# Attention and whitening: theta and phi projected in four passes a tile, a new step table, and y summed by an accumulating DMA

**Profiler page.** The page is one execution under the profiler, slowest core; times in us unless marked ns, Lnnn a source line. Parts: engine busy times, 40 slices in busy tenths (PEclk is TensorE's granted clock), DMA queues, the critical chain, the costliest instruction groups (busy, mean ns, idle before and its releaser), DMA issues. The chain is left out here.

```text
span 2709.4 us, 35436 instructions
## 1 busy us (share of the span) xinstructions
PE 2553.2 (94%) x10883; PEld 1837.4 (68%) x10883; DVE 1920.3 (71%) x2505; ACT 1756.6 (65%) x3091; POOL 1471.1 (54%) x1032
## 2 busy tenths in 40 slices
PE   5999999999999999999999999999999995899998
PEld 3666666666666666666666666666666663688887
DVE  7677777777777777777777777777777653566665
ACT  5667676767666676767667677676767660355555
POOL 3566666666666666666666666666656661111111
PEclk8999999999999999999999999999999996899999
DMA  2323233332323232323232323232322223699995
GB/s 83 109 86 96 91 94 94 90 98 75 110 73 103 84 102 86 102 86 102 86 102 86 102 79 108 79 97 83 101 78 79 78 71 140 220 358 355 356 356 216
DMA packets 167875, 338.18 MB, mean 125 GB/s; under 512 B 85280, under 2 KB 85664, under 8 KB 167712
## 3 DMA queue, kind: packets, MB, share of 16 engines
q1 hardware_dynamic: 149280, 269.09, 32.0%
q0 software_dynamic: 18432, 67.12, 6.1%
HBM read 201.66 MB, written 134.22 MB: 124 GB/s over the span
## 5 line engine op out<-in xcount | busy, mean ns | idle before, releaser
L588 ACT ACTIVATE dump<-ps_scores,neg_max 128x1024 bf16<-128x1024 f32 x512 | 570.2, 1114 | 402.0 <-DVE neg_max L689 399.3
L511 PE MATMUL ps_oy<-e_val,g_val 128*128 128x512 f32 x1536 | 786.1, 593 | 0.0
L596 ACT ACTIVATE e_val<-ps_st 128x512 f32<-128x512 f32 x1024 | 589.5, 597 | 261.3 <-PE ps_st L488 257.2
L689 DVE TENSOR_REDUCE neg_max<-ps_scores 128x1 fp32r<-128x1024 f32 x512 | 623.8, 1219 | 64.7 <-PE ps_scores L451 61.8
L451 PE MATMUL ps_scores<-phi,theta 96*128 96x512 f32 x1024 | 526.9, 596 | 6.2 <-ACT dump L588 6.2
L488 PE MATMUL ps_st<-theta,phi 97*128 97x512 f32 x1024 | 450.2, 440 | 52.8 <-ACT e_val L596 48.8
L796 POOL TENSOR_TENSOR x_lo<-x_raw,x_hi 128x1024 fp32r<-128x1024 f32 x126 | 300.2, 2383 | 318.0 <-ACT x_hi L557 318.0
L819 POOL TENSOR_TENSOR y_split<-y_val,y_split 128x1024 fp32r<-128x1024 f32 x127 | 304.3, 2396 | 224.1 <-DVE y_split L738 224.1
L451 PEld LDWEIGHTS ps_scores<-phi,theta 96*128 96x128 f32 x1024 | 195.7, 192 | 253.4 <-issue 234.6
L806 POOL TENSOR_TENSOR e_lo<-e_val,e_hi 128x512 fp32r<-128x512 f32 x256 | 341.4, 1333 | 20.5
L488 PEld LDWEIGHTS ps_st<-theta,phi 97*128 97x128 f32 x1024 | 192.5, 188 | 180.1 <-ACT e_val L596 116.8
(11 more groups left out here) (174 smaller groups left out, 4671.5 us busy)
## 6 DMA issues: line engine op xcount, KB each, us to landing
x_raw<-in_xT SPq DMA_DIRECT2D x128, 512.0 KB, 3.6
x_nat<-in_xN SPq DMA_DIRECT2D x128, 512.0 KB, 5.6
y_spill<-y_val SPq DMA_DIRECT2D x127, 512.0 KB, 2.9
theta<-y_spill SPq DMA_DIRECT2D x64, 512.0 KB, 6.3
y_split<-y_spill SPq DMA_DIRECT2D x64, 512.0 KB, 6.4
out<-y_val POOLq DMA_DIRECT2D x64, 512.0 KB, 6.1
out<-x_nat POOLq DMA_DIRECT2D x64, 512.0 KB, 6.1
theta<-neg_max SPq DMA_DIRECT2D x512, 0.5 KB, 3.2
```

The lines of the kernel that those rows point to most:

```text
L511: pe.matmul(acc, g_val[:, u, b, :], e_val[:, q % RING, :], start=first, stop=last).then_inc(s_av, 1)
L588: act.activation(dump[:, k % 2, :], half_of("chunk", k), ACT.Exp, bias=neg_max[:, t % TURNS, j:j + 1].bitcast(F32), accum_out=total[:, t % ...
L596: act.activation(e_val[:, q % RING, :], ps_st[:, q % 2, :], ACT.Exp).then_inc(s_e, 1)
L689: dve.tensor_reduce(neg_max[:, t % TURNS, j:j + 1], half_of("chunk", k), AX.X, ALU.max, negate=True).then_inc(s_max, 1)
```

**Starting point.**

| what | value |
|---|---|
| time, median of 3 runs | 2711.21 us |
| the profiled execution's own time | 2711.1 us |
| its span in the trace | 2709.4 us |
| mean granted TensorE clock | 0.981 |
| busy: PE / PEld | 2553.2 us (94%) / 1837.4 us (68%) |
| busy: DVE / ACT / POOL | 1920.3 us (71%) / 1756.6 us (65%) / 1471.1 us (54%) |
| DMA moved | 338.18 MB, mean 125 GB/s |

**Task.**

```python
def _L0_conv_ref(x, w_theta, w_phi, w_g, w_out, sigma):      # C = 256, Ca = 32, Cg = 128
    theta = jnp.einsum('bhwc,cd->bhwd', x, w_theta).reshape(B, H * W, -1)
    phi = _maxpool2x2(jnp.einsum('bhwc,cd->bhwd', x, w_phi)).reshape(B, H // 2 * (W // 2), -1)
    attn = jax.nn.softmax(jnp.einsum('bnd,bmd->bnm', theta, phi), axis=-1)
    g = _maxpool2x2(jnp.einsum('bhwc,cd->bhwd', x, w_g)).reshape(B, H // 2 * (W // 2), -1)
    attn_g = jnp.einsum('bnm,bmd->bnd', attn, g).reshape(B, H, W, -1)
    return sigma * jnp.einsum('bhwd,dc->bhwc', attn_g, w_out) + x

def _L1_conv_ref(x, gamma, beta):
    f = x_flat - mean                                        # c x n, n = 65536
    ff = (1 - EPS) * (f @ f.T / (n - 1)) + EPS * eye(c)
    inv_sqrt = solve_triangular(cholesky(ff, lower=True), eye(c), lower=True)
    return (inv_sqrt @ f) * gamma + beta
```

**Patch.**

- theta and phi: one weight tile `w_tp` of 128 columns holds theta hi, phi hi, theta lo and phi lo, 32 columns each. Both x_hi halves go through all 128 columns, both x_lo halves through the 64 hi columns alone: four passes a tile, where there were six. Partitions 64 to 127 of the result hold the part that the lo weights make; ScalarE copies them out of PSUM (`rest_tp`), VectorE adds them to partitions 0 to 63 into `tp_val` (`sum_tp`), and the PSUM half is free after that and `pool_g`. Rounding, maximum over windows and rests then read SBUF, three steps later (`STACK_STEPS`).
- the further copies of theta hi and phi hi on other partitions are made by two DMAs a tile, not by ScalarE.
- `sum_y` is an accumulating DMA from GpSimd's queue instead of a GpSimd addition.
- sigma is multiplied into w_out once at the start, and the `scale` step of each tile is gone.
- the step table: last moments of an image at step 61 instead of 57; `split_x` five steps after a projection instead of two; `split_y` at block 7 on VectorE and at block 0 of the next but one tile on GpSimd (5 and 5 before); `split_g` in two parts; loads of x later; `maximum` first in VectorE's step.

```diff
-    MOMENT_STEPS = (13, 29, 45, 57)
+    MOMENT_STEPS = (13, 29, 45, 61)
+    STACK_STEPS = (4, 10, 14, 20, 24, 30, 34, 40)
+    XHI_STEPS = (6, 12, 16, 22, 26, 34, 36, 42)
...
+                dve.tensor_scalar(w_o[:, :], w_o[:, :], sig[:, 0:1], None, ALU.mult).then_inc(s_wscaled, 1)
+                pairs = [(raw[:, :, :], w_tp[:, :, k * DA:(k + 1) * DA], w_tp[:, :, (k + 2) * DA:(k + 3) * DA])
+                         for k, raw in enumerate((w_t, w_p))]
...
+            project_at = {step: k for step, kind, k in items if kind == "project"}
+
+            def projected(q, steps, later=0):
+
+                image, step = divmod(q - later, STEPS)
+                if step not in steps:
+                    return None
+                return project_at.get(image * STEPS + PROJ_STEPS[steps.index(step)])
...
+                    def second_phi(k):
+                        buf, place = which(k)
+                        cols = slice(place * P, (place + 1) * P)
+                        sp.wait_ge(s_phihi, k + 1)
+                        sp.dma_start(phi[DA:2 * DA, buf, cols].bitcast(F32),
+                                     phi[0:DA, buf, cols].bitcast(F32)).then_inc(s_copied[buf], 16)
+
+                    def third_theta(k):
+                        buf, place = which(k)
+                        cols = slice(place * NT, (place + 1) * NT)
+                        sp.wait_ge(s_th_hi, k + 1)
+                        sp.dma_start(theta[2 * DA:3 * DA, buf, cols].bitcast(F32),
+                                     theta[0:DA, buf, cols].bitcast(F32)).then_inc(s_copied[buf], 16)
...
                         elif kind == "project":
-                            pe.wait_ge(s_th_lo, k + 1)
+                            pe.wait_ge(s_sum, k + 1)
                             pe.wait_ge(s_gpool, k + 1)
...
-                        for cc in range(CC):
-                            pe.matmul(acc, w_tp_hi[:, cc, :], x_hi[:, slot, cc, :], start=(cc == 0), stop=False)
-                            pe.matmul(acc, w_tp_lo[:, cc, :], x_hi[:, slot, cc, :], start=False, stop=False)
+                        pe.matmul(acc, w_tp[:, 0, :], x_hi[:, slot, 0, :], start=True, stop=False)
                         if k >= 2:
                             pe.wait_ge(s_xlo, k - 1)
                         for cc in range(CC):
-                            last = pe.matmul(acc, w_tp_hi[:, cc, :], x_lo[:, slot, cc, :],
-                                             start=False, stop=(cc == CC - 1))
+                            pe.matmul(acc[0:2 * DA, :], w_tp[:, cc, 0:2 * DA], x_lo[:, slot, cc, :],
+                                      start=False, stop=False)
+                        last = pe.matmul(acc, w_tp[:, 1, :], x_hi[:, slot, 1, :], start=False, stop=True)
                         last.then_inc(s_tp, 1)
...
+                    def rest_tp(k):
+                        act.wait_ge(s_tp, k + 1)
+                        if k >= 2:
+                            act.wait_ge(s_sum, k - 1)
+                        act.copy(tp_val[2 * DA:, k % 2, :], half_of("project", k)[2 * DA:, 0:NT]).then_inc(s_tprest, 1)
...
+                    def phi_hi(k):
...
-                        act.copy(phi_hi[SHIFT:, k % 2, :], phi_pool[SHIFT:, k % 2, :]).then_inc(s_phihi, 1)
-                        act.wait_ge(s_phihi, k + 1)
-                        for m in range(2):
-                            act.copy(phi[m * DA:(m + 1) * DA, buf, cols],
-                                     phi_hi[SHIFT:, k % 2, :].bitcast(F32)).then_inc(s_phi, 1)
+                        act.copy(phi[0:DA, buf, cols], phi_pool[:, k % 2, :]).then_inc(s_phihi, 1)
...
+                    def sum_tp(k):
+                        dve.wait_ge(s_tprest, k + 1)
...
+                        dve.tensor_tensor(tp_val[0:2 * DA, k % 2, :], half_of("project", k)[0:2 * DA, 0:NT],
+                                          tp_val[2 * DA:, k % 2, :], ALU.add).then_inc(s_sum, 1)
...
-                        dve.wait_ge(s_recip, t + 1)
-                        dve.tensor_scalar(scale[:, t % 2, :], recip[:, t % 2, :], sig[:, 0:1], None,
-                                          ALU.mult).then_inc(s_scale, 1)
...
+                        _n, kind, k = at_step.get(q - 1, (None, None, None))
+                        if kind == "chunk":
+                            maximum(k)
                         if b in (3, 5) and t >= 1:
                             residual(t - 1, b // 5)
-                        if b == 5 and t >= 1:
+                        if b == 7 and t >= 1:
                             split_y(t - 1)
...
+                        elif kind == "project":
+                            pool_g(k)
+                            sum_tp(k)
+                            pool_phi(k)
+                        k = projected(q, STACK_STEPS)
+                        if k is not None:
+                            theta_lo(k)
+                            phi_lo(k)
...
                     def sum_y(t):
                         pool.wait_ge(s_y, 2 * (t + 1))
                         if t >= 1:
-                            pool.wait_ge(s_ysum, t)
-                        pool.tensor_tensor(y_sum[:, :, :], y_sum[:, :, :], y_val[:, t % 3, :, :],
-                                           ALU.add).then_inc(s_ysum, 1)
+                            pool.wait_ge(s_ysum, 16 * t)
+                        pool.dma_start(y_sum[:, :, :], y_val[:, t % 3, :, :], accum_op=ALU.add).then_inc(s_ysum, 16)
...
-                        if b == 5 and t >= 1:
-                            split_y(t - 1)
-                        if b == 1 and t >= 2:
-                            sum_y(t - 2)
                         if q + SPLIT_AHEAD < last_q and is_split(q + SPLIT_AHEAD):
                             split_e(q + SPLIT_AHEAD)
+                        if b == 6 and t >= 1:
+                            sum_y(t - 1)
+                        if b == 0 and t >= 2:
+                            split_y(t - 2)
```

More of the change, by code:

```diff
@@ L133, in attention_whitening_kernel @@
         s_const0 = sem("s_const0")
+        s_ysum = sem("s_ysum")
+        s_wscaled = sem("s_wscaled")
         s_const = sem("s_const")
@@ L161, in attention_whitening_kernel @@
         s_phihi = isem("s_phihi")
-        s_phi = isem("s_phi")
+        s_tprest = isem("s_tprest")
+        s_sum = isem("s_sum")
+        s_copied = [isem("s_copied0"), isem("s_copied1")]
         s_philo = isem("s_philo")
@@ L227, in _ @@
                 dve.wait_ge(s_setup_dma, 16 * SETUP_LOADS)
-                tp = [(w_t[:, :, :], slice(k * DA, (k + 1) * DA)) for k in range(3)]
-                tp.append((w_p[:, :, :], slice(3 * DA, P)))
-                pairs = [(raw, w_tp_hi[:, :, cols], w_tp_lo[:, :, cols]) for raw, cols in tp]
+                dve.tensor_scalar(w_o[:, :], w_o[:, :], sig[:, 0:1], None, ALU.mult).then_inc(s_wscaled, 1)
+                dve.wait_ge(s_wscaled, 1)
+                pairs = [(raw[:, :, :], w_tp[:, :, k * DA:(k + 1) * DA], w_tp[:, :, (k + 2) * DA:(k + 3) * DA])
+                         for k, raw in enumerate((w_t, w_p))]
                 pairs += [(w_gs[:, :, :], w_g_hi[:, :, :], w_g_lo[:, :, :]), (w_o[:, :], w_o_hi[:, :], w_o_lo[:, :])]
@@ L360, in _ @@
                     if opening:
-                        for k in range(4, TILES + 2):
-                            load_xt(k)
+                        for k in range(TILES):
+                            if k + 4 < TILES + 2:
+                                load_xt(k + 4)
+                            third_theta(k)
+                        for k in range(TILES):
+                            second_phi(k)
+                        sp.wait_ge(s_copied[0], 32 * TILES)
                         for t in range(2):
@@ L371, in _ @@
                         t, b = divmod(q, MB)
-                        _n, kind, k = at_step.get(q - 4, (None, None, None))
-                        if kind == "project" and k + 4 < loads:
+                        k = projected(q, XHI_STEPS, 2)
+                        if k is not None and k + 4 < loads:
                             load_xt(k + 4)
+                        k = projected(q, STACK_STEPS, 1)
+                        if k is not None:
+                            third_theta(k)
+                            second_phi(k)
                         if b == 5 and t >= 1:
@@ L390, in _ @@
                         sp.wait_ge(s_row[k], 16 * NC * len(range(2 + k, rows, 2)))
+                        sp.wait_ge(s_copied[k], 32 * TILES * len(range(2 - k, GROUP, 2)))
                 @block.tensor
@@ L446, in scores @@
                             done = TILES * (1 if opening else image)
-                            pe.wait_ge(s_phi, 2 * done)
+                            pe.wait_ge(s_copied[image % 2], 32 * TILES * (1 if opening else (image + 1) // 2))
                             pe.wait_ge(s_philo, done)
@@ L557, in split_x @@
                         act.copy(x_hi[:, k % 2, :, :], x_raw[:, k % 2, :, :]).then_inc(s_xhi, 1)
```

(75 more changed lines are left out.)

31 lines of the change are left out of this document (16 added, 15 removed).

**Effect.** Run time went up by 12.0%.

| what | before | changed |
|---|---|---|
| time, median | 2711.2 us | 3037.36 us (3026.56 to 3041.16, 4 runs) |
| ratio, 95% interval | | 1.1197 (1.1168 to 1.1225) |
| profiled execution's own time / span | 2711.1 / 2709.4 us | 3041.16 / 3039.5 us |
| mean granted TensorE clock | 0.981 | 0.935 |

What follows compares the result with a forecast made beforehand. It took TensorE to bound the main stream: 2711 us, less 60 for dropped passes, plus 5 for the opening's longer chain and the last accumulation, less a few for shorter waits, gave 2652 us, range 2630 to 2684.

Steps and rivals of the forecast that it cites:

- both at about zero: TensorE's remaining waits: met more often by a faster TensorE, shortened by later moments, earlier half release and moved split_y; about zero.
- What leaves TensorE leaves the time, as long as the other engines keep up: Main stream, bound by TensorE: PE busy 384.32 us in 400, DVE 299.07, ACT 277.19, POOL 254.23; saved passes save time.
- About even: ScalarE trades copies for copies; VectorE gains an addition near 0.7 us and loses the 740 ns scale step a tile.
- taking load away from the residual: Main stream: split_y moved away from the residual shortens TensorE's wait for y_val, 11.0 us in 1600; counted within about zero.
- y_val comes free in time: Accumulating DMA of the y sum: it has nearly three tiles, about 50 us, before y_val is wanted again.
- VectorE and GpSimd less to quarrel over: Main stream: GpSimd loses 2406 ns a tile, leaving less contention with VectorE in SBUF; no time was given for it.
- The way to the other side: Copies by DMA and accumulating DMA delay maxima rows and stacked phi, 0.6 us a tile; near 2725 us; slower 0.05.
- the gain of the two passes: Theta and phi projection: two of six passes go, 0.235 us each over 128 tiles, about 60 us, 56 in main stream.

**Why the prediction was wrong: it added up work, and the change is made of handoffs.**

**The main cause.** The prediction forecast 2652 us, and the kernel took 3037.4. The change cuts two TensorE passes a tile and pays for them with a chain that goes back and forth between ScalarE and VectorE: ScalarE copies the part that the lo weights make out of PSUM, VectorE adds it, ScalarE rounds the sum, VectorE takes the rest (the value less its rounded part). Each engine works in a fixed order. The rests of theta and phi stand in the very step in which ScalarE rounds, ahead of VectorE's next maximum over scores. From 400 to 2000 us VectorE waits 82.3 us for theta's rounded copy, 1.01 us a tile, and behind it wait the maximum, ScalarE's exponential over the same scores, and TensorE, which needs the half of PSUM that they lie in. With the two rests moved one step later and nothing else, the kernel took 2890.5 us instead of 3037.4: 147 of the 326 us. VectorE's wait for the copy was gone, and so was TensorE's wait for that half before a projection (38.6 us in 1600). The rest itself got no faster (932 ns on average against 779), so it was the order that paid. This handoff is the largest share of the loss that was isolated, and less than half of it.

With the four-pass projection in the old step table the kernel took 3253.6 us, against 2711.2 before; so the projection and its chain lose without the new table too, and lose more. That run doesn't price the handoffs alone: theta's rest also ran beside GpSimd's x_lo (the rest of x) in all 72 cases and took 1.86 us on average, where it had taken 0.68.

**The step that failed: the longer and the shorter waits, "both at about zero".** The prediction set waits that a faster TensorE meets more often against waits that the table shortens, with no row to size either, and had no term for the waits that the longer chain adds on VectorE. TensorE's idle time went from 0.69 to 2.46 us a tile. The shortening that was expected did happen at the moments (13.3 us in 1600 to none), and was lost in the waits for y_val, a tile's y (11.0 to 75.3), for the rows of maxima that a DMA brings (none to 52.0), and for the PSUM half before a projection (0.3 to 38.6).

**"What leaves TensorE leaves the time, as long as the other engines keep up"** named the condition and then tested it by busy time: 299 us of VectorE's work and 277 of ScalarE's in 400. The other engines did keep up by that measure, and were even less busy after (254 and 241). They did not keep up in latency. A wait in an engine's fixed order delays all that stands behind it, and before the change there was little room: two halves of PSUM, released by a chain of a 1.22 us maximum and a 1.11 us exponential, every second step.

**"About even" for ScalarE and VectorE** held as sums of durations: the addition takes 0.68 us, and the step that multiplied by sigma, 0.74 us, is gone. It left out the standing still. VectorE's waits around the projection went from 8.0 us in 1600 (for the g passes) and 39.2 (for theta's copy) to 82.6 for the g passes, 55.0 for the copy of the lo part and 82.3 for theta's copy. Before, the window maximum of phi ran while TensorE made the g passes; now the maximum of g comes first and has to wait for them.

**y_val.** The table also puts VectorE's maximum ahead of the residual, the step that writes y_val and that TensorE waits for before its second output half. With the residual first again and nothing else, the kernel took 2958.0 us, 79 less (one run). The prediction read the table as taking load away from the residual (y_split moved) and didn't see the 1.2 us maximum put in front of it.

**The accumulating DMA.** That y_val comes free in time was right. What was overlooked is the traffic beside it: issued just ahead of the rows of maxima, it took 8.6 us to land and the rows 6.9 us instead of 3.2. Issued three of the stream's steps later, when the rows had gone out, the same DMA brought 2966.8 us, 71 less (one run); it landed in 4.5 us and the rows in 4.0. The Trainium skill, DMA: Bandwidth & Descriptors, section Issuing engines are not separate DMA queues, says that DMAs started by different engines run on the same 16 DMA engines and interleave. The rows are issued by SyncE and the sum by GpSimd, and the trace agrees: 6.9 us with the sum just ahead of them, 4.0 with it elsewhere.

**"VectorE and GpSimd less to quarrel over"** was right, and got no term in the sum. With the rests one step later, the residual first and the sum three steps later, the kernel took 2872.3 us with GpSimd's addition and 2795.8 with the accumulating DMA, 77 less; VectorE was busy 13.6 us a tile under the one and 12.7 under the other, and theta's rest took 1530 and 1236 ns on average. The Trainium skill, SBUF — State Buffer, section Who interferes with whom, states that a VectorE instruction with two inputs in SBUF contends with a GpSimd instruction that reads SBUF. The traces agree: before, theta's rest had one input in PSUM and took 683 to 685 ns in all 92 cases; with both in SBUF, beside GpSimd's x_lo, with the four-pass projection in the old table, it took 1484 to 2008 ns in all 72.

**The clock** was not in the sum. PE's busy time a tile should have fallen by 0.47 us (the passes over 64 weight columns took about as long as the others, 411 against 422 ns on average) and rose by 0.7, so the slower clock costs about 1.2 us a tile, an estimate from these two. The stream ran at a granted clock of 0.94 to 0.95 where it had been 1.00. After an idle stretch of 2.92 us passes started 0.43 us apart instead of 0.24, at a granted clock of 0.50, the lower of its two levels.

**The way to the other side** in the prediction was that DMAs delay the rows of maxima, with 2725 us. That mechanism was found, but it was neither the largest nor alone. Its price also doesn't follow from its own terms: 0.6 us a tile on top of a fully lost gain is 2711 + 128 x 0.6 = 2788 us. Even that is 249 us short.

**What stays open.** With the rests a step later, the residual ahead of the maximum and the accumulating DMA three steps later the kernel still took about 84 us more than before. TensorE there is idle 1.40 us a tile, 0.7 more than before, and busy 16.5 us as before, though it makes two passes fewer, at a granted clock of 0.98; so the gain of the two passes was seen in no run. VectorE waits 77.2 us in 1600 for the g passes and 64.1 for the copy of the lo part, and TensorE 93.8 for exponentials (39.0 before). That these belong together is likely and wasn't tried, and neither was the order of the two maxima behind the projection. Nor do the single edits add up: the sum put back on GpSimd and the residual first together took 3026.4 us, though the second alone took 2958.0 (one run each); each run shows what its edit does in the stream that it was made in.

**What to carry to other kernels.**

In a stream in which every engine follows a fixed order, price a change by its handoffs (an engine waiting for what another has just made). For each new wait between engines ask what the other engine has in front of the awaited instruction and what stands behind the wait, and put consumer and producer at least one step apart. Low busy shares don't say that there is room: here every engine became less busy while the stream became slower. And a large DMA belongs away from the small ones that something waits for: here two different engines issued them, and its place was worth about 70 us.

**What the runs showed of the hardware that was not expected.**

- An accumulating DMA of 512 KB from SBUF to SBUF landed after 8.6 us next to the other DMAs of its block, and after 4.5 us at a quieter one. Issuing it kept GpSimd for 0.87 us, where its own addition took 2.4.
- Small DMAs of 0.5 KB issued behind it landed after 6.9 us instead of 3.2 (4.0 with the large one at another block), and even their issue on SyncE's queue went from 601 to 1214 ns (median), and back to 602 with the large one at another block.
- A VectorE subtraction over 32 x 512 values with both inputs in SBUF took 0.68 us when GpSimd was idle and up to 2.88 beside GpSimd's work; with one input in PSUM it took 0.683 to 0.685 us in all 92 cases of the kernel before.
